# A selective scan: units scaled by a broadcast column, step sizes of chunk 0 made earlier, the last read on VectorE

### Which function is being tuned?

```python
def mamba_block(x, ...):                       # 256 inner channels, 16 states
    u, z = jnp.split(x @ in_proj_w.T, 2, axis=-1)
    u = jax.nn.silu(causal_dwconv(u, conv_w, conv_b))
    dt, Bm, Cm = jnp.split(u @ x_proj_w.T, ...)
    delta = jax.nn.softplus(dt @ dt_proj_w.T + dt_proj_b)
    A = -jnp.exp(A_log)
    def step(h, inp):
        d_t, u_t, b_t, c_t = inp
        h = jnp.exp(d_t[..., None] * A) * h + (d_t * u_t)[..., None] * b_t[:, None, :]
        return (h, jnp.einsum('bdn,bn->bd', h, c_t))
    y = scan(step) + u * D
    return (y * jax.nn.silu(z)) @ out_proj_w.T
```

### Which lines change?

The units of VectorE and GpSimd are made by a tensor_tensor with a broadcast column in place of a tensor_scalar. The first step's units are all VectorE's. The two products for the step sizes of chunk 0 come before the third xd product and the last gates, in the two banks that the norm's turns used; the other late products move to other banks and one place forward. The last of the 64 reads is VectorE's.

```diff
-UNITS_FIRST = ["dve"] * 6 + ["pool"] * 2
-UNITS_BY = ["act"] * 6 + ["dve"] + ["pool"]
+UNITS_FIRST = ["dve"] * 8
+UNITS_BY = [["act"] * 6 + ["dve"] + ["pool"], ["act"] * 6 + ["dve"] + ["pool"]]
...
             items += [("u", s, h) for h in range(NH2) if s < NC]
+            items += [("dt", 0, 0), ("dt", 0, 1)] if s == NC else []
             items += [("xd", s - 2, 0)] if s >= 2 else []
             items += [("gate", s - 1, h) for h in range(NH2) if s >= 1]
         TAIL = len(items)
-        items += [("dt", 0, 0), ("dt", 0, 1), ("xd", NC - 1, 0)]
-        items += [("dt", c, h) for c in range(1, NC) for h in range(NH2)]
-        bank_of = [k % RING for k in range(TAIL)] + [0, 1, 2, 3, 4, 5, 0, 1, 2]
-        du_banks = [3, 6, 4, 6]
+        items += [("dt", 1, 0), ("dt", 1, 1), ("xd", NC - 1, 0)]
+        items += [("dt", c, h) for c in range(2, NC) for h in range(NH2)]
+        ringed = [item for item in items[:TAIL] if item[0] != "dt"]
+        bank_of = [RING + item[2] if item[0] == "dt" else ringed.index(item) % RING for item in items[:TAIL]]
+        bank_of += [1, 2, 3, 0, 6, 7, 1]
+        b_bank = [4, 5]
+        du_banks = [2, 4, 6, 4]
...
-                pe.wait_ge(read_ready, NH2 * q + h + 1)
+                if (q, h) == (STEPS - 1, 1):
+                    pe.wait_ge(last_read, 1)
+                else:
+                    pe.wait_ge(read_ready, NH2 * q + h + 1)
...
             turn_b(1)
+            turn_du(0)
             make(TAIL + 5)
             make(TAIL + 6)
-            turn_du(0)
-            make(TAIL + 7)
-            make(TAIL + 8)
             turn_du(1)
...
+            def scaled(q, j):
+                dve.tensor_tensor(units[q % 2][:, j, :], du_T[:, UNITS * (q // NS) + j, :],
+                                  b_scale(q, j).broadcast_to([P, D_IN]), ALU.mult).then_inc(dve_units, 1)
...
-                dve.tensor_scalar(units[q % 2][:, j, :], du_T[:, UNITS * (q // NS) + j, :], b_scale(q, j), None,
-                                  ALU.mult).then_inc(dve_units, 1)
+                scaled(q, j)
...
+            dve.wait_ge(summed, NH2 * STEPS - READS)
+            dve.tensor_tensor(read[reading(STEPS - 1, 1)][:, :], state[half(STEPS - 1, 1)][:, :],
+                              c_rows[(STEPS - 1) % 2][:, :], ALU.mult).then_inc(last_read, 1)
             times_gate(NSC - 1)
...
-                pool.tensor_scalar(units[q % 2][:, j, :], du_T[:, UNITS * (q // NS) + j, :], b_scale(q, j), None,
-                                   ALU.mult).then_inc(pool_units, 1)
+                pool.tensor_tensor(units[q % 2][:, j, :], du_T[:, UNITS * (q // NS) + j, :],
+                                   b_scale(q, j).broadcast_to([P, D_IN]), ALU.mult).then_inc(pool_units, 1)
...
+                    if i == NH2 * STEPS - 1:
+                        continue
                     pool.wait_ge(scanned, i + 1)
```

More of the change, by code:

```diff
@@ L288, in mamba_state @@
         read_ready = m.sem("read_ready")
+        last_read = m.sem("last_read")
         summed = m.sem("summed")
@@ L301, in mamba_state, with at_bank @@
         TAIL = len(items)
-        items += [("dt", 0, 0), ("dt", 0, 1), ("xd", NC - 1, 0)]
-        items += [("dt", c, h) for c in range(1, NC) for h in range(NH2)]
-        bank_of = [k % RING for k in range(TAIL)] + [0, 1, 2, 3, 4, 5, 0, 1, 2]
-        du_banks = [3, 6, 4, 6]
+        items += [("dt", 1, 0), ("dt", 1, 1), ("xd", NC - 1, 0)]
[5 more added lines that the diff above has]
+        du_banks = [2, 4, 6, 4]
         reader = {"u": raw_copied, "xd": xd_ready, "dt": delta_ready, "gate": gate_ready}
+        def at_bank(b):
+            return acc[:, b, :] if b < RING else turned[:, b - RING, :]
         def bank(what, c, h=0):
-            return acc[:, bank_of[items.index((what, c, h))], :]
+            return at_bank(bank_of[items.index((what, c, h))])
         def turned_du(c):
@@ L340, in b_scale, with maker @@
             return b_cols[:, UNITS * (q // NS) + j, RANK + q % NS:RANK + q % NS + 1]
+        def maker(q, j):
+            return (UNITS_BY[q % 2] if q else UNITS_FIRST)[j]
         def units_by(who, q):
-            return [j for j in range(UNITS) if (UNITS_FIRST if q == 0 else UNITS_BY)[j] == who]
+            return [j for j in range(UNITS) if maker(q, j) == who]
         def units_made(who, q, j):
@@ L354, in turn_b @@
             def turn_b(k):
-                pe.wait_ge(norm.copied, NC)
+                if k == 0:
+                    pe.wait_ge(xd_ready, NC - 1)
+                else:
+                    pe.wait_ge(gate_ready, NH2 * (NC - 1) + 1)
                 for c in range(NB * k, NB * (k + 1)):
@@ L359, in turn_b @@
                         at = (TPC * (c - NB * k) + j) * XDBL
-                        last = pe.transpose(turned[:, k, at:at + XDBL], xd[0:XDBL, tile(TPC * c + j)], g["ident"][0:XDBL, 0:XDBL])
+                        last = pe.transpose(acc[:, b_bank[k], at:at + XDBL], xd[0:XDBL, tile(TPC * c + j)], g["ident"][0:XDBL, 0:XDBL])
                 last.then_inc(b_turned, 1)
@@ L366, in turn_du @@
                     pe.wait_ge(delta_ready, NH2 * 2)
+                    pe.wait_ge(xd_ready, NC)
                 elif c == 1:
@@ L369, in turn_du @@
                 elif c == 2:
-                    pe.wait_ge(delta_ready, NH2 * 2 + 1)
-                    pe.wait_ge(du_copied, 1)
+                    pe.wait_ge(delta_ready, NH2 * 3 + 1)
                 else:
@@ L384, in make @@
                 before = [j for j in range(k) if bank_of[j] == bank_of[k]]
-                if before:
+                if what == "dt" and c == 0:
+                    pe.wait_ge(norm.copied, NC)
+                elif before:
                     what0, c0, h0 = items[before[-1]]
@@ L408, in place @@
                     if h == 0:
-                        who = (UNITS_FIRST if q == 0 else UNITS_BY)[j]
+                        who = maker(q, j)
                         pe.wait_ge(unit_sem[who], units_made(who, q, j))
@@ L583, in copy_b @@
                 dve.tensor_copy(b_cols[:, UNITS * k:UNITS * (k + 1), :],
-                                turned[:, k, 0:UNITS * XDBL].rearrange("p (j n) -> p j n", j=UNITS)).then_inc(b_copied, 1)
+                                acc[:, b_bank[k], 0:UNITS * XDBL].rearrange("p (j n) -> p j n", j=UNITS)).then_inc(b_copied, 1)
+            def scaled(q, j):
+                dve.tensor_tensor(units[q % 2][:, j, :], du_T[:, UNITS * (q // NS) + j, :],
+                                  b_scale(q, j).broadcast_to([P, D_IN]), ALU.mult).then_inc(dve_units, 1)
             def unit(q, j):
@@ L624, in _ @@
                     dve.wait_ge(du_copied, 1)
-                    dve.tensor_scalar(units[0][:, j, :], du_T[:, j, :], b_scale(0, j), None, ALU.mult).then_inc(dve_units, 1)
+                    scaled(0, j)
             copy_turned(1)
@@ L643, in _ @@
                     times_gate(q // NS - 1)
+            dve.wait_ge(scanned, NH2 * STEPS)
+            dve.wait_ge(c_loaded[(STEPS - 1) % 2], 16 * (STEPS // 2))
+            dve.wait_ge(summed, NH2 * STEPS - READS)
+            dve.tensor_tensor(read[reading(STEPS - 1, 1)][:, :], state[half(STEPS - 1, 1)][:, :],
+                              c_rows[(STEPS - 1) % 2][:, :], ALU.mult).then_inc(last_read, 1)
             times_gate(NSC - 1)
```

### Where does the old version spend its time?

The page is one execution under the profiler, slowest core; times in us unless marked ns, Lnnn a source line. Parts: engine busy times, 40 slices in busy tenths (PEclk is TensorE's granted clock), DMA queues, the critical chain, the costliest instruction groups (busy, mean ns, idle before and its releaser), DMA issues. The chain is left out here.

```text
span 1961.4 us, 49259 instructions
## 1 busy us (share of the span) xinstructions
PE 1833.9 (93%) x19070; PEld 1004.9 (51%) x19070; DVE 1565.6 (80%) x3436; ACT 1214.5 (62%) x2417; POOL 545.5 (28%) x530
## 2 busy tenths in 40 slices
PE   6999988999799999999999979999879999999987
PEld 2555554444355555555444435555543555555554
DVE  6899965666789999996656558999668999999855
ACT  4787723122268888887422247877353888888855
POOL 0799920000200000004000007999430000000042
PEclk9999998999789999999999999999996999999999
DMA  5122200311302222222031111222022232322200
GB/s 167 56 97 90 94 1 1 89 52 33 114 25 52 51 52 51 52 39 42 1 82 49 43 45 55 97 86 97 1 63 65 50 56 56 56 56 56 32 23 23
DMA packets 58311, 110.19 MB, mean 56 GB/s; under 512 B 18935, under 2 KB 28677, under 8 KB 56669
## 3 DMA queue, kind: packets, MB, share of 16 engines
q1 hardware_dynamic: 57788, 106.51, 20.9%
q10 hardware_dynamic: 288, 0.52, 0.1%
HBM read 90.38 MB, written 16.22 MB: 54 GB/s over the span
## 5 line engine op out<-in xcount | busy, mean ns | idle before, releaser
L1803 ACT ACTIVATE a_probs<-a_ps_k 128x512 f32<-128x512 f32 (+3 forms) x1280 | 599.2, 545 | 215.5 <-PE a_ps_k L1702 134.1
L1684 PE MATMUL a_ps_q<-a_k_op,a_q_op 84*32 84x512 bf16 (+7 forms) x5120 | 537.1, 366 | 22.5 <-DVE a_maxes L1864 9.2
L1867 DVE TENSOR_REDUCE a_maxes<-a_ps_q 128x1 f32<-128x512 f32 x768 | 504.4, 686 | 67.2 <-PE a_ps_q L1684 64.3
L1698 PE MATMUL a_ps_k<-a_q_op,a_k_op 87*32 87x512 bf16 (+7 forms) x5120 | 514.0, 352 | 3.3 <-ACT a_probs L1803 2.7
L1720 PE MATMUL a_ps_o<-a_probs,a_vh 128*32 128x512 f32 (+3 forms) x2752 | 317.0, 505 | 0.9 <-ACT a_probs L1803 0.8
L1684 PEld LDWEIGHTS a_ps_q<-a_k_op,a_q_op 72*32 72x32 bf16 (+1 forms) x5120 | 187.2, 97 | 170.3 <-DVE a_maxes L1867 69.3
L1698 PEld LDWEIGHTS a_ps_k<-a_q_op,a_k_op 75*32 75x32 bf16 (+1 forms) x5120 | 185.0, 96 | 128.4 <-ACT a_probs L1803 76.6
L1864 DVE CUSTOM_DVE_ANT_0 a_ps_q<-a_ps_q,all_c_mask_q 128x128 f32<-128x128 f32 (+3 forms) x512 | 248.1, 496 | 2.6 <-PE a_ps_q L1684 1.3
L1125 ACT ACTIVATE e_silu<-e_psg,all_me_b 128x512 f32<-128x512 f32 x128 | 87.7, 687 | 228.1 <-PE e_psg L1057 228.1
L1948 POOL CAST a_max_parts<-a_neg_max 128x16 bf16<-128x16 f32 x32 | 6.3, 197 | 705.0 <-DVE a_neg_max L1872 705.0
L1208 DVE SCALAR_TENSOR_TENSOR e_mid<-e_psv,all_me_b,e_silu 128x512 f32<-128x512 f32 x128 | 95.7, 749 | 129.2 <-PE e_psv L1059 125.3
(11 more groups left out here) (298 smaller groups left out, 2923.2 us busy)
## 6 DMA issues: line engine op xcount, KB each, us to landing
e_w_rows<-e_comb SPq DMA_DIRECT2D x64, 256.0 KB, 3.1
a_q_op<-a_q_parts SPq DMA_DIRECT2D x30, 288.0 KB
a_k_op<-a_k_parts SPq DMA_DIRECT2D x30, 288.0 KB
m0st_c_rows<-m_c_rows SPq DMA_DIRECT2D x16, 512.0 KB
m0st_later<-m_c_rows SPq DMA_DIRECT2D x16, 512.0 KB
m1st_c_rows<-m_c_rows SPq DMA_DIRECT2D x16, 512.0 KB
m1st_later<-m_c_rows SPq DMA_DIRECT2D x16, 512.0 KB
a_outputs<-a_o_sb SPq DMA_DIRECT2D x448, 18.0 KB
```

The costliest lines, as they stand in the source:

```text
L1684: last = pe.matmul(ps_q[32 * r:32 * r + 32, use % QB, 0:width], q_op[h % SLOT][0:NR, part(t, r)], k_op[h % SLOT][0:NR, kc * CH:kc * CH + w ...
L1698: last = pe.matmul(ps_k[32 * r:32 * r + 32, b % KB, 0:width], k_op[h % SLOT][:, part(j, r)], q_op[h % SLOT][:, c * CH + first:c * CH + fir ...
L1803: act.activation(probs[:, n % PSLOT, 0:width], ps_k[:, b % KB, 0:width], ACT.Exp).then_inc(exp_done, 1)
L1867: dve.tensor_reduce(found, bank, AX.X, ALU.max).then_inc(q_read, 1)
```

### How fast was the old version?

| | |
|---|---|
| median of 3 runs | 1966.84 us (1964.56 to 1968.27) |
| profiled execution | 1963.21 us, span 1961.4 us |
| first scan's 32 steps | scans from 63.65 us on, last gate product from 250.62 us on |
| busy from 87.0 to 159.8 us (72.80 us) | PE 71.40, DVE 72.80, ACT 64.64, POOL 72.80 |
| units on DVE, first scan | 33, 328 to 2155 ns, median 1173 |
| units on POOL, first scan | 33, 922 to 1036 ns, median 962 |
| delta*u on DVE (two SBUF inputs, 128x1024) | 1215 ns each |
| last two reads of the first scan, POOL | start 243.89 and 246.19, 2.35 us each |

### What was predicted before the run?

GpSimd was taken to bound the steady steps, TensorE's drive those where GpSimd has buffers ahead. Steps 5 us, head 2.3 and end 0.4 make 7.7 us a scan, twice 15.4: 1951.4 us, 1943 to 1961 in 8 of 10 cases.

### Did it help?

The edit saved 0.59% of the run time.

Six runs of each kernel gave 1951.88 us (1949.34 to 1957.39) against 1964.40 (1959.26 to 1968.27), a ratio of 0.9941 with a 95% interval of 0.9919 to 0.9962: about 11.6 us less (7.5 to 15.9); the medians lie 12.5 us apart. The profiled execution took 1949.34 us. The ratios of the experiments are taken to twelve further runs of the kernel before (1962.19 to 1971.58 us), without a slow one of 2404.69 us at a granted clock of 0.738.

The account below looks back on a forecast made before the run.

Parts of the forecast that it names:

- GpSimd sets the pace of the steps, so its shorter unit is the gain: Steady part of each scan: GpSimd runs without a gap at 5.6 us a step, VectorE waits for it; 5.35 after.
- A GpSimd tensor_tensor on 256 columns takes 0.72 us: GpSimd's unit: estimated from 2.36 us for 1024 columns and 1.27 for 512, against 0.96 as tensor_scalar.
- About 24 of the 32 steps are paced by GpSimd and lose 0.24 us each, counted as 5 us a scan: Steps of a scan: 0.24 us saved in each step GpSimd paces, 5 to 6 us a scan, counted as 5.
- VectorE's unit may push GpSimd back a little: Steady steps: VectorE's unit, still with two SBUF inputs, may wait for GpSimd and delay it; 5 us a scan counted.
- 0.34 us a unit: Steady steps, slower case: VectorE's unit holds the port longer, GpSimd's step becomes 5.7 us, 2.5 us lost a scan.
- The moved products let scanning begin 2.3 us earlier: Head of each scan: moved products fit TensorE's 1.82 us gap, ScalarE's 1.86 us idle closes, scanning begins 2.3 us earlier.
- the way to the slower side: Steps and head: GpSimd loses 0.34 us a unit, eight first VectorE units eat the head's gain; 1972 us, slower 0.04.
- The last read on VectorE saves 0.4 us: End of each scan: a VectorE read of about 1.2 us replaces one of 2.35, mostly hidden by TensorE's sum; 0.4 us.

### Why the prediction landed and where it was wrong

The kernel went from 1964.40 to 1951.88 us; 1951.4 was forecast, from a median of 1966.84. **The main cause is the form of GpSimd's one unit per step.** With that unit alone put back to tensor_scalar the kernel took 1970.74 us, 0.3% slower than before the change, and the steady stretch of a scan (from the scan of the third half step to the start of the 63rd of the 64 reads) went from 166.4 to 175.6 us; before the change it was 171.8.

- *GpSimd sets the pace of the steps, so its shorter unit is the gain: held.* GpSimd has no gap in the steady part before, and none over 0.12 us after, but for one of 2.5 to 2.6 us between the two halves of the tokens in both. With both units as tensor_tensor a step takes 5.40 us; with GpSimd's as tensor_scalar beside VectorE's tensor_tensor it takes 5.72, so VectorE's new form is not where the gain comes from.
- *A GpSimd tensor_tensor on 256 columns takes 0.72 us: the size was off.* The line through 512 and 1024 columns missed both values that occur: 0.60 to 0.62 us alone, 0.80 beside VectorE's unit. The tensor_scalar took 0.92 at least. The Trainium skill, "GPSIMD Engine Reference", section 4.1, has one-input elementwise work on GpSimd at about line rate and two-input work about twice as slow as on VectorE; by that the swap would lengthen the unit. The measurement decides: 0.92 fell to 0.61.
- *About 24 of the 32 steps are paced by GpSimd and lose 0.24 us each, counted as 5 us a scan: 5.4 to 5.5 measured.* The count was too low and the price too high. GpSimd was busy for 12.00 of the 12.00 us from 75 to 87 us too, where TensorE seemed to set the pace, so nearly its whole queue counted: from its wait in the third half step to the 63rd read it took 169.43 us before (from 74.46) and 163.95 after (from 72.63), with 29 units in each, so 0.19 us a unit.
- *VectorE's unit may push GpSimd back a little: right, and it was the largest loss.* With VectorE's unit alone put back to tensor_scalar the kernel took 1945.49 us, 6.4 less than the changed kernel by the medians, and GpSimd's unit 0.66 us in place of 0.80. VectorE's tensor_tensor ends 0.28 us behind the read it waits for, its tensor_scalar 0.15, and GpSimd's next unit is longer by about that difference. The forecast's price for this, 0.34 us a unit, was too high; measured are 0.14.
- *The moved products let scanning begin 2.3 us earlier: this step failed.* These are the two products for the step sizes of chunk 0, now ahead of the third xd product (xd is the product that holds the step sizes, B and C). They did fit into TensorE's gap: ScalarE copies the third chunk of xd 5.49 us after the second before and after. ScalarE's softplus also ended 2.4 us earlier, 17.56 us after the copy of the second chunk (chunk 1) in place of 19.94. But the time from that copy to the first scan grew by 0.45 and 0.35 us. The prediction ended the head at the softplus, and its end is VectorE's work: its second delta\*u product, its copies and its first units, which share their time with GpSimd's delta\*u products. That product started only 0.6 us earlier. It began behind GpSimd's first and took 3.27 us in place of 1.22; with GpSimd made to wait for it, it took 1.22 and the four units behind it 4.80. With all eight first units on VectorE the first scan came 25.0 us after the copy, with two back on GpSimd 23.9, and 24.6 before the change. With the old order and all else changed it was 27.0, as GpSimd's second product then met VectorE's first units. The forecast had named these units as the way to the slower side, but left them out of its sum.
- *The last read on VectorE saves 0.4 us: 0.6 measured between the kernel before and the changed one; no run takes this alone out.* The read itself took 1.78 us and not 1.2, as it waits out GpSimd's last: it ended 1.08 us behind that one, and 1.08 to 1.09 in the two kernels with one of the units put back. TensorE's last two sums then run without a gap, 3.70 us for eight products.

So the sum that the traces support is 0.5 to 1.1 us lost in a head (to the third half step's scan), 5.4 to 5.5 won in the steps and 0.6 at the end: 10.5 us for both scans, not 15.4. That the time came out within 0.5 us of the forecast is in good part luck. The median that it started from was 2.4 us above the one of six runs, and the measured difference, 12.5 us by the medians and 11.6 by the ratio (7.5 to 15.9), is above 10.5. What the last one or two microseconds are stays open. Between single traces the time up to the first copy of xd chunk 1, with the same instructions, differed by up to 3.2 us, more than what is left.

VectorE's wait for GpSimd itself is what the Trainium skill, "SBUF — State Buffer", section "Who interferes with whom", describes: a VectorE instruction with two SBUF inputs contends with a GpSimd instruction that reads SBUF, and the one that issues first holds the port for its whole length. The trace agrees: 1.22 us alone, 3.27 when GpSimd's 2.35 us product started 0.17 us before.

### What carries over to other kernels?

When two engines hold each other up, look for the one that really works without a gap, and price every instruction of its queue, also in stretches where another engine seems to lead: here 0.19 us on one small instruction was worth 5.4 us a scan. A busy row alone does not tell which one that is: VectorE was busy for 72.80 of 72.80 us before too, but its unit took 1.17 us there with the wait for GpSimd inside, and 0.33 at the least. Change the form of an operation engine by engine, since the same swap that won 9 us a scan on GpSimd lost 3.5 on VectorE. A transfer of work in a head is priced by the last engine before the loop, and moving a product forward also moves what it collides with.

### What was not expected of the hardware?

A GpSimd tensor_scalar with a column of scalars took 0.92 us for 128x256 where a tensor_tensor with that column broadcast took 0.61. A VectorE instruction that waits behind GpSimd also costs GpSimd: its next unit, 0.61 us alone, took 0.66 behind VectorE's tensor_scalar and 0.80 behind its tensor_tensor (as a tensor_scalar 0.92 alone, 0.96 and 1.10).
